# Second MLP product from f16 halves, with a tap and a row product moved to GpSimd

### Which function is being tuned?

```python
x = layernorm(x + residual, ln1_g, ln1_b)
h = gelu(x @ mlp_w1 + mlp_b1)
x = x + h @ mlp_w2 + mlp_b2
x = layernorm(x, ln2_g, ln2_b)
h = x
x = layernorm(h)
q = silu(short_conv_1d(x @ Wq + bq, q_conv))     # 4 taps along time; k and v alike
out_gate = silu(x @ Wg + bg)
```

### What does the change do?

The second MLP product becomes three f16 products per block: high and low halves of the scaled activations against high and low halves of the scaled weights. ScalarE writes each high half (`high_hidden`) behind its GELU, VectorE each low half (`low_hidden`), and the GELU output shrinks to a ring of four chunks. The product takes the chunks in the outer loop and waits for each to be split. The sum after it multiplies by a column that undoes the scales. GpSimd takes over the first of the four convolution taps and the row product of the first norm; the two row biases are added to one another once, so its row operations stay two per pair. The weight scale of the second product is taken in the embedding stage from two more reductions, and the weights are split once at the start of the layers. The core of the diff:

```diff
+        hid = s.sb("hid", [P, RING, W])
+        hid_halves = s.sb("hid_halves", [P, 2, HK, W], FP16)
...
-                def shift_x3(i, slot):
-                    pool.wait_ge(rows_loaded, 32)
+                def scale_x3(i, slot):
+                    if isinstance(i, int) and i == 0:
+                        pool.wait_ge(rows_loaded, 32)
+                        nc.gpsimd.tensor_tensor(rows[:, 1], rows[:, 1], rows[:, 2], ALU.add).then_inc(biases_summed, 1)
+                        pool.wait_ge(biases_summed, 1)
+                    pool.wait_ge(normed[0], done(i))
+                    pool.wait_ge(x4_ready, done(i - SLOTS))
+                    nc.gpsimd.tensor_tensor(x3b[:, slot], x2[:], row(0), ALU.mult).then_inc(x3_scaled, 1)
                     pool.wait_ge(x3_scaled, done(i))
-                    nc.gpsimd.tensor_tensor(x3[:, slot], x3[:, slot], row(1), ALU.add).then_inc(x3_ready, 1)
-
-                def shift_x3_again(i, slot):
-                    pool.wait_ge(x3_ready, done(i))
-                    pool.wait_ge(x4_ready, done(i - SLOTS))
-                    nc.gpsimd.tensor_tensor(x3b[:, slot], x3[:, slot], row(2), ALU.add).then_inc(x3b_ready, 1)
+                    nc.gpsimd.tensor_tensor(x3b[:, slot], x3b[:, slot], row(1), ALU.add).then_inc(x3b_ready, 1)
+
+                def take_taps(i, numbers):
+                    for n in numbers:
+                        pool.wait_ge(pre_ready, done(i * NQ + n))
+                        pool.wait_ge(conv_stored[n], stored_to(i * 2))
+                        pool.sem_inc(p_gate, 1)
+                        nc.gpsimd.tensor_scalar(conv_out[:, n].rearrange("p (b t) -> p b t", t=T), pre[:, n, :, KC - 1:KC - 1 + T],
+                                                cols[:, b_conv + n * KC + KC - 1:b_conv + n * KC + KC], None, ALU.mult).then_inc(tap_ready, 1)
+
+                def taps_first(i, slot):
+                    take_taps(i, range(3))
+
+                def taps_rest(i, slot):
+                    take_taps(i, range(3, NQ))
...
-                turns(pool, [(third_norm, 3), (copy_modes, 0), (first_scales, 1), (second_scales, 2), (shift_x3, 1), (shift_h, 2),
-                             (shift_x3_again, 1), (add_output_bias, 2)], NP)
+                turns(pool, [(third_norm, 3), (copy_modes, 0), (first_scales, 1), (taps_rest, 4), (second_scales, 2), (shift_h, 2),
+                             (scale_x3, 1), (taps_first, 3), (add_output_bias, 2)], NP,
+                      own={NP + 1: [(third_norm, 3), (taps_rest, 4), (second_scales, 2), (taps_first, 3), (shift_h, 2), (add_output_bias, 2)]})
...
-                    dve.wait_ge(rows_loaded, 32)
-                    dve.wait_ge(normed[0], done(i))
-                    dve.wait_ge(x3b_ready, done(i - SLOTS))
-                    nc.vector.tensor_tensor(x3[:, slot], x2[:], row(0), ALU.mult).then_inc(x3_scaled, 1)
-
                 def convolve(i, numbers):
                     for n in numbers:
                         u = i * NQ + n
                         kind, hf = n // H2, n % H2
 
-                        dve.wait_ge(pre_ready, done(u))
-                        dve.wait_ge(conv_stored[n], stored_to(i * 2))
-                        for k in range(KC):
+                        for k in range(1, KC):
                             tap = KC - 1 - k
                             w = cols[:, b_conv + n * KC + tap:b_conv + n * KC + tap + 1]
-                            src = pre[:, n, :, tap:tap + T]
-                            out = taps[:, k % 2] if k < KC - 1 else conv_out[:, n].rearrange("p (b t) -> p b t", t=T)
-                            if k == 0:
-
+                            whole = conv_out[:, n].rearrange("p (b t) -> p b t", t=T)
+                            if k == 1:
+                                dve.wait_ge(tap_ready, done(u))
                                 dve.wait_ge(conv_done, done(u - 1))
-                                ins = nc.vector.tensor_scalar(out, src, w, None, ALU.mult)
                             else:
-                                dve.wait_ge(conv_step, (u * (KC - 1)) + k)
-                                ins = nc.vector.scalar_tensor_tensor(out=out, in0=src, scalar=w, in1=taps[:, (k - 1) % 2],
-                                                                     op0=ALU.mult, op1=ALU.add)
+                                dve.wait_ge(conv_step, (u * (KC - 2)) + k - 1)
+                            ins = nc.vector.scalar_tensor_tensor(out=taps[:, k % 2] if k < KC - 1 else whole, in0=pre[:, n, :, tap:tap + T], scalar=w,
+                                                                 in1=taps[:, (k - 1) % 2] if k > 1 else whole, op0=ALU.mult, op1=ALU.add)
                             ins.then_inc(conv_done if k == KC - 1 else conv_step, 1)
...
+                        js = slice(bb * NT // 2, (bb + 1) * NT // 2)
+                        last = nc.vector.scalar_tensor_tensor(out=x4[:, js].rearrange("p c n -> p (c n)"), in0=p_y[bb][:, :],
+                                                              scalar=hid_cols[:, 1:2], in1=x3b[:, slot, js].rearrange("p c n -> p (c n)"),
+                                                              op0=ALU.mult, op1=ALU.add)
...
+                def low_hidden(i, numbers):
+
+                    for k in numbers:
+                        dve.wait_ge(hid_high, done(i * HK + k))
+                        nc.vector.scalar_tensor_tensor(out=hid_halves[:, 1, k], in0=hid[:, k % RING], scalar=hid_cols[:, 0:1],
+                                                       in1=hid_halves[:, 0, k], op0=ALU.mult, op1=ALU.subtract).then_inc(hid_split, 1)
+
+                def low_front(i, slot):
+                    low_hidden(i, range(HK // 2))
+
+                def low_rear(i, slot):
+                    low_hidden(i, range(HK // 2, HK))
+
+                def low_w2(i, slot):
+                    dve.wait_ge(w2_high, 1)
+                    nc.vector.scalar_tensor_tensor(out=w2[:, 1].rearrange("p k n -> p (k n)"), in0=w2_whole, scalar=scale_cols[:, 2, 2:3],
+                                                   in1=w2[:, 0].rearrange("p k n -> p (k n)"), op0=ALU.mult, op1=ALU.subtract).then_inc(w2_split, 1)
...
-                turns(dve, [(copy_modes_turned, 0), (third_stats, 2), (front, 0), (convolve_first, 3), (split_xn, 2),
-                            (convolve_rest, 3), (after_mlp, 1), (front_scale, 0), (scale_h, 1)], NP, own=own)
+                turns(dve, [(copy_modes_turned, 0), (third_stats, 2), (front, 0), (low_front, 1), (convolve_one, 3), (low_rear, 1),
+                            (convolve_three, 3), (split_xn, 2), (convolve_last, 3), (after_mlp, 1), (front_scale, 0), (scale_h, 1)], NP, own=own)
...
+                def high_hidden(i, k):
+
+                    act.wait_ge(gelu_done, done(i * HK + k))
+                    nc.scalar.activation(hid_halves[:, 0, k], hid[:, k % RING], ACT.Copy, scale=hid_cols[:, 0:1]).then_inc(hid_high, 1)
+
                 def mlp(i, slot):
 
                     act.wait_ge(down_done, done(i - 1))
                     for k in range(HK):
                         act.wait_ge(up_done, done(i * HK + k))
-                        nc.scalar.activation(hid[:, k], p_h[k % 2][:, :], ACT.Gelu, bias=bias_up[:, k:k + 1], scale=up_scale)\
+                        act.wait_ge(hid_split, done(i * HK + k - RING))
+                        nc.scalar.activation(hid[:, k % RING], p_h[k % 2][:, :], ACT.Gelu, bias=bias_up[:, k:k + 1], scale=up_scale)\
                             .then_inc(gelu_done, 1)
+                        if k > 0:
+                            high_hidden(i, k - 1)
+                    high_hidden(i, HK - 1)
...
+                def high_w2(i, slot):
+                    act.wait_ge(w2_loaded, 16)
+                    nc.scalar.activation(w2[:, 0].rearrange("p k n -> p (k n)"), w2_whole, ACT.Copy, scale=scale_cols[:, 2, 2:3]).then_inc(w2_high, 1)
...
-                    for j in blocks:
-                        for k in range(HK):
-                            if j == 0:
-                                pe.wait_ge(gelu_done, done(i * HK + k))
-                            last = nc.tensor.matmul(p_y[j // 2][:, (j % 2) * D:(j % 2 + 1) * D], hid[:, k, j * P:(j + 1) * P],
-                                                    w2[:, k], start=(k == 0), stop=(k == HK - 1))
+                    for k in range(HK):
+                        pe.wait_ge(hid_split, done(i * HK + k))
+                        for j in blocks:
+                            for m, (of_w, of_x) in enumerate(HALVES):
+                                last = nc.tensor.matmul(p_y[j // 2][:, (j % 2) * D:(j % 2 + 1) * D], hid_halves[:, of_x, k, j * P:(j + 1) * P],
+                                                        w2[:, of_w, k], start=(k + m == 0), stop=(k == HK - 1 and m == 2))
                     return last
 
                 def mlp_down_first(i, slot):
 
-                    pe.wait_ge(w2_loaded, 16)
```

(92 more changed lines are left out.)

11 lines of the change are left out of this document (3 added, 8 removed).

### Where does the old version spend its time?

One profiled execution on the slowest core, in us unless ns is written; L12 is line 12 of the kernel. 1 busy time (PEld: TensorE's weight loads), 2 busy tenths in 40 slices (PEclk: granted clock), 3 DMA queues, 4 the chain that ended last, 5 costly groups with the idle time before them and its releaser, 6 DMA issues. The chain is left out here.

```text
span 3751.0 us, 60209 instructions
## 1 busy us (share of the span) xinstructions
PE 3503.8 (93%) x14607; PEld 2215.7 (59%) x14607; DVE 3232.6 (86%) x4425; ACT 2041.0 (54%) x4223; POOL 2469.1 (66%) x2898
## 2 busy tenths in 40 slices
PE   6879999999999997499999999999999999999698
PEld 5755656565656564255555555555555555666586
DVE  7845878787778778699999999999999999999598
ACT  3315777676767675444445554544455455445574
POOL 6704444444444442688888888888888888776564
PEclk9989999999999998799999999999999999999899
DMA  5523555555555555400111111101111111100894
GB/s 157 172 58 72 112 114 113 112 116 107 119 106 121 105 119 105 125 29 17 45 34 32 35 34 44 35 20 48 34 34 34 31 48 34 31 0 0 274 306 162
DMA packets 783111, 308.63 MB, mean 82 GB/s; under 512 B 680753, under 2 KB 721202, under 8 KB 783026
## 3 DMA queue, kind: packets, MB, share of 16 engines
q1 hardware_dynamic: 753426, 284.81, 30.9%
q10 hardware_dynamic: 25504, 18.68, 1.6%
q0 software_dynamic: 4096, 4.20, 0.6%
HBM read 137.74 MB, written 136.31 MB: 73 GB/s over the span
## 5 line engine op out<-in xcount | busy, mean ns | idle before, releaser
L1473 ACT ACTIVATE scan_S<-scan_S,scan_alpha 128x256 f32<-128x256 f32 x2048 | 790.1, 448 | 848.0 <-DVE scan_Sq L1556 538.4
L1346 POOL TENSOR_TENSOR scan_uk<-scan_u,scan_qk 128x512 f32<-128x512 f32 x1024 | 1106.8, 1102 | 79.1 <-POOL scan_u L1336 69.7
L1703 PE MATMUL scan_S<-scan_uk,scan_ident 128*128 128x512 f32 x2048 | 1025.4, 616 | 54.8 <-ACT scan_S L1473 32.5
L1715 PEld LDWEIGHTS scan_p_o<-scan_Sq,scan_ident 128*128 128x128 f32 x4096 | 779.3, 190 | 322.8 <-issue 242.8
L1715 PE MATMUL scan_p_o<-scan_Sq,scan_ident 128*128 128x256 f32 x4096 | 968.0, 379 | 0.0
L1546 DVE TENSOR_TENSOR scan_Sk<-scan_S,scan_qk 128x1024 f32<-128x1024 f32 x512 | 626.4, 1223 | 31.6 <-PE scan_S L1703 30.7
L1550 DVE TENSOR_REDUCE scan_r<-scan_Sk 128x64 f32<-128x1024 f32 x512 | 627.1, 1225 | 17.6
L1703 PEld LDWEIGHTS scan_S<-scan_uk,scan_ident 128*128 128x128 f32 x2048 | 343.8, 189 | 474.2 <-POOL scan_uk L1346 364.2
L1556 DVE TENSOR_TENSOR scan_Sq<-scan_S,scan_qk 128x1024 f32<-128x1024 f32 x512 | 621.7, 1214 | 2.0 <-PE scan_S L1703 1.9
L710 POOL TENSOR_SCALAR lay_vare<-lay_mv 128x4 f32<-128x4 f32 x96 | 48.5, 506 | 615.6 <-DVE lay_mv L780 611.3
L1024 PE MATMUL lay_p_y<-lay_w,lay_hid 128*128 128x256 f32 x2048 | 447.4, 379 | 0.0
(11 more groups left out here) (215 smaller groups left out, 4251.2 us busy)
## 6 DMA issues: line engine op xcount, KB each, us to landing
scratch_qkv<-lay_conv_out SPq DMA_DIRECT2D x378, 128.0 KB, 3.4
scan_qk<-scratch_qkv SPq DMA_DIRECT2D x128, 256.0 KB, 2.7
scratch_residual<-emb_x SPq DMA_DIRECT2D x64, 256.0 KB, 2.1
lay_res<-scratch_residual ACTq DMA_DIRECT2D x32, 512.0 KB, 4.5
scratch_hidden<-lay_h_out SPq DMA_DIRECT2D x32, 512.0 KB, 2.6
scratch_gate<-lay_gate SPq DMA_DIRECT2D x32, 512.0 KB, 3.8
scan_v<-scratch_qkv SPq DMA_DIRECT2D x64, 256.0 KB, 3.6
fin_o<-scratch_o SPq DMA_DIRECT2D x64, 256.0 KB, 4.4
```

Of the source, the lines that this page charges most:

```text
L1346: nc.gpsimd.tensor_tensor(uk[x][:, gs], us, over_d(1, slot, at, t), ALU.mult).then_inc(uk_ready[x], 1)
L1473: last = nc.scalar.activation(S[x][:, g], S[x][:, g], ACT.Copy, scale=alpha[:, x * GC + g, bass.ds(n, 1)])
L1703: last = nc.tensor.matmul(S[x][:, bank * 2:bank * 2 + 2].rearrange("p g e d -> p (g e d)"), ident[:], uk[x][:, bank * 2:bank * 2 + 2].rear ...
L1715: last = nc.tensor.matmul(p_o[slot][:, 0:2 * G * DH], ident[:], Sq[:, slot, e].rearrange("p t g d -> p (t g d)"), start=(e == 0), stop=(e ...
```

### How long did it take before?

| quantity | value |
|---|---|
| median of 3 runs | 3750.95 us (3744.31 to 3751.36) |
| profiled execution, own time | 3752.85 us |
| its span | 3751.0 us |
| mean granted TensorE clock | 0.979 |
| PE busy | 3503.8 us (93%) |
| VectorE (DVE) busy | 3232.6 us (86%) |
| GpSimd (POOL) busy | 2469.1 us (66%) |
| ScalarE (ACT) busy | 2041.0 us (54%) |

### What happened to the run time?

Run time went up by 6.8%.

The changed kernel takes 4004.81 us (4001.09 to 4007.25, four runs) against 3751.01 us: a ratio of 1.068, 95% interval 1.0666 to 1.0693, slower by 254 us. The profiled execution spans 4005.4 us.

What follows compares the result with a forecast made beforehand. PE looked like the bound at 37.2 us a pair, but VectorE's closed loop would rise to about 38.3: 1.1 us over 31 pairs is 34 us, plus some 3 for splitting weights, giving 3788 us, between 3740 and 3835.

Steps and rivals of the forecast that it cites:

- PE gives up 3.4 us a pair and little reaches the end: Layers stage: second product falls from 14.0 to about 10.6 us a pair on PE, mostly hidden by VectorE's in-order loop.
- VectorE's closed loop has at most 0.9 us of slack: Layers stage: only the 0.9 us residual-load wait is slack, so VectorE's loop is already about 36.3 us a pair.
- the residual load the second largest wait: VectorE in the layers: waits on the residual load of 18.9 us, 0.9 a pair, behind ScalarE's 74.8 us.
- Eight low halves of 0.66 us, 5.3 us a pair: VectorE's added split work in the layers, each 512-column low half estimated from the 1.2 us of a 1024-column split.
- The change takes 4.1 us a pair from VectorE, so its work rises by 1.2: VectorE loses six first taps of 0.486 us and a 1.2 us row product, but gains 5.3 us of low halves.
- Some 0.3 us more waiting for the norm, 0.3 us for the copies: VectorE's loop: removed row product lengthens the norm wait, about 0.3 us net; low halves following ScalarE's copies, 0.3 us.
- Three microseconds for the start: Splitting the second product's weights adds some 3 us once.
- The sum: VectorE's loop goes from about 36.3 to about 38.3 us a pair with the added work and waits.
- the 37.2 us a pair, from a count: Layers stage before the change: 800 us hold 129 first taps, six to a pair, so 21.5 pairs.
- The strongest rival: Low halves cost about 0.5 us, residual wait vanishes, loop falls to 36.2 us: about 3720 us; faster by over 0.2%: 0.22.

### Why was the prediction right in direction and far off in size?

The forecast was 37 us slower; the kernel became 254 us slower. **The main cause: VectorE's in-order turn, not TensorE, set the pace of a pair, and the split of the activations put some 5 us of work on it.** With the f16 product alone, nothing moved to GpSimd and the low half of the projections' input taken two convolutions earlier than in the changed kernel, a pair took 43.0 us instead of 37.8: VectorE was busy 34.6 us instead of 29.4 and idle 8.4 us as before. That kernel took 3922.7 us, 174 of the 254 us. In the changed order, which takes that low half only after four convolutions, the split alone took 3980.4 us, 58 more. GpSimd's moves added the last 24. These shares hold for undoing the parts in this order; on the kernel before, GpSimd's moves alone cost 75 us (3825.2), and with the low half taken earlier only 3 (3925.6 against 3922.7).

- *PE gives up 3.4 us a pair and little reaches the end.* Right, and nothing reached it. The second product fell from 14.0 to 10.6 us, but PE was busy 36.8 us a pair after and 37.5 before, as part of the projections ran at a granted clock of 0.50, and it idled 9.3 us a pair instead of 0.2.
- *VectorE's closed loop has at most 0.9 us of slack.* Borne out: the loop runs from the sums after the MLP through GpSimd's scales and ScalarE's norm back to VectorE's row product. With the split alone and the earlier low half, none of VectorE's waits was on PE, the wait for the residual load was down to 0.2 us a pair, and the pair grew by what VectorE's work grew. The forecast called the residual load the second largest wait and passed over a larger one, for GpSimd's bias on the row product (46.3 us of 800, 2.2 a pair); it was 2.2 us after the change too, so the miss does not lie there.
- *Eight low halves of 0.66 us, 5.3 us a pair.* About right where GpSimd kept clear: 5.5 us a pair. In the changed kernel it was 7.6 us, since one in eight waited out GpSimd's output bias and lasted 2.84 us instead of 0.74.
- *The change takes 4.1 us a pair from VectorE, so its work rises by 1.2.* This is the step that failed first: the sum took the operations off VectorE and held the price of those that stay. In the full change VectorE's work rose by 4.0 us a pair (33.4 against 29.4): the low halves cost 2.3 us more than forecast, and the convolutions' remaining products 14.4 us instead of 13.6. With only the taps and the row product moved, VectorE's busy time fell by 0.7 us, from 29.4 to 28.7; one operation a pair took 2.72 us instead of 0.75 while GpSimd ran an add of two inputs, and the convolutions beside GpSimd's taps up to 1.18 us.
- *Some 0.3 us more waiting for the norm, 0.3 us for the copies.* The failed step that cost as much: idle time rose by 4.3 us a pair. The wait for the norm grew from 3.6 to 5.9 us and that for the residual load from 0.9 to 3.4. The forecast counted the operations that were added and did not follow where they stand: the low half of the projections' input came behind eight low halves and four convolutions, PE waited 7.3 us a time for its transposition, its granted clock in the layers fell from 1.00 to 0.90, and ScalarE, in order too, came late to the projections and so to the norm and the load. Moving that one step by two convolutions gave back 79 us in the changed kernel.
- *Three microseconds for the start.* Not settled: the first instruction of the layers stage came at 244.5 us instead of 235.9, but the edited kernels with the same first stage had it anywhere between 239.7 and 245.9 us, and the kernel with GpSimd's moves alone, whose first stage is that of before, at 239.7.
- *The sum.* 36.3 us with 1.2, 0.3 and 0.3 more is 38.1 us and not 38.3, some 6 us less in the end; and the 37.2 us a pair, from a count, was 37.8 us as spacing. Both are small beside the miss.

The strongest rival, that PE's saving shows at about 3720 us, would have needed a VectorE loop of 36 us. Cutting the low halves to 8 columns, with GpSimd's moves in place, still left 43.4 us a pair in the changed order and 41.6 with the earlier step; the traces point to GpSimd's late scales and ScalarE's norm behind them, which no run isolates. Cutting ScalarE's copies as well changed nothing (3881.4 against 3878.2 us). The low halves cut without GpSimd's moves were not tried; nor is the price isolated that VectorE pays for running beside GpSimd's add, since moving the output bias held up the transposition in the DMA queue (4379.4 us).

In the trace with GpSimd's moves alone, GpSimd's two-input add stretched a VectorE operation to 2.72 us from 0.75. Its one-input taps did not shut VectorE out in this way: in the changed kernel three taps in a row took 5.8 us, and VectorE finished six of its two-input operations meanwhile, each in 0.74 to 1.06 us. The Trainium skill ("SBUF — State Buffer", section "SBUF: two separate sides") says that a VectorE instruction with two SBUF inputs and a GpSimd instruction that reads SBUF exclude each other for the whole instruction. The trace agrees for the add, and not for the taps. The Trainium skill ("Perfetto Trace Analysis", section "Optimizing Scalar/DVE Operations") warns that offloading between those two engines might not help; here 4.1 us moved brought 0.7.

### What carries over to other kernels?

An engine that is busy 78% of the time can be the bound, as VectorE was here: add its fixed waits on engines that it feeds itself, and see whether any wait is on the engine that looks full. When work moves onto such an engine, follow where it stands in the order and what was queued behind it, since a step that comes late idles the engines downstream, and their later steps come back as waits. Work moved to GpSimd is not free for VectorE: count what stays against the two-input operations that will run beside it.

### What did the runs show of the hardware?

- GpSimd's add of two 128x1024 f32 inputs and a VectorE operation with two SBUF inputs held each other up: the VectorE record grew from 0.75 to 2.72 us, GpSimd's from 2.35 to 2.77. VectorE's statistics (0.41 us) and its sums from PSUM (0.69 us) were not stretched beside such an add or a tap.
- GpSimd's 128x512 f32 product with a column took 1.56 us beside those, and 1.9 to 2.1 us beside two-input VectorE operations; the same tap on VectorE took 0.486 us.
- After 7.1 us of idling, at a granted clock of 0.50, PE took 4.35 us for 12 f16 passes; the next 12, at 1.00, took 2.75 us.
- A store that waits in the DMA queue holds up the transposition behind it: the later output bias made a pair 58.0 us long, where it was 43.3.
